# One block of attention-weighting matmuls per head instead of two, in a single-core attention and mixture-of-experts kernel

## The chip, the cores and the metric

The kernel runs on one core of one Trainium2 chip, in one launch. The metric is device time in microseconds, the median of three executions; lower is better. Beside it there is the profile of one execution, taken by the hardware profiler. Engines are named as the profile names them: PE is TensorE (matmuls and transposes), PEld its weight loads, DVE is VectorE, ACT is ScalarE, POOL is GpSimd, and SP is the queue that issues most of attention's DMAs.

## The reference, cut to what matters

```
x: (8, 256, 512); ctx: (8, 256, 128) serves as keys and as values
q = layernorm(x)                       # 32 query heads of 16, 8 key heads of 16
scores  = q . k / 4                    # each key head serves 4 query heads
weights = softmax(scores, axis=keys)
x = x + (weights . v)
x = x + moe_ffn(layernorm(x))          # 8 experts, top 2, and one shared expert
```

The change is in the attention. The mixture of experts takes the larger part of the time, and no line of it is touched.

## The kernel before

**Turns and slots.** Attention goes through the eight batches in order, one *turn* each (turns 0 to 7 below). A turn goes through the eight key heads k, and for each through the two halves of its 256 keys or queries (tc = 0 and 1). That gives 16 *slots*, numbered 2k + tc. Two slots make a *pair*, which belongs to one head: the even slot is tc = 0, the odd one tc = 1. Every engine runs its own instruction list written in this order, and semaphores hold them together.

**What PE does in a slot**, in this order (`turn` of the tensor block):

- S (L868, `score`): the scores of this batch for head k and key half tc, two matmuls of 512 columns into `ps_score[:, tc]`. It waits until the exponential of the slot two back has been taken (`exp_done`).
- M0 (L856, `score_for_max`): scores of the *next* batch, laid out with queries on the partitions, so that their row maxima can be taken; two matmuls of 256 columns into bank 0 of `ps_max`. It waits for `max_taken` of the reduction that last read this bank, one slot earlier.
- W (L881, `weigh`): probabilities times values, of head k - 1, key half tc. Four products, each into 32 columns of the array, add into `ps_out[:, k % 2]`. They are fp32, and the trace shows each as two matmul records, so 8 for a slot. For k = 0 it is head 7 of the batch before.
- M1: as M0, into bank 1 of `ps_max`.
- a *job*, in nine of the 16 slots: slot 0 `max_b` and slot 8 `max_a` (L830, transposes of the split maxima), slots 1 and 3 `query_0` and `query_1` (L821), slot 4 `key` (L825), slots 6 and 7 `out_b0` and `out_b1`, slots 12 and 13 `out_a0` and `out_a1` (L836). They share the bank `ps_job`, and each waits until the job before it has been read out.

**What DVE does in a slot**: a reduction of M0's bank and one of M1's (L578, R0 and R1 below), then its part of the job: `q_rest` (L564) for a query, `k_rest` (L571) for a key, a copy to `max_rows` (L608), or a reciprocal and a product (L615, L620) for an output. After slots 7 and 15 it splits the maxima it has gathered into two bf16 parts (L595, L597, `split_max`); the job of the slot that follows waits for them. In turn 6 its slots 1 to 6 hold also a `bn_stats` (L671); in turn 0 the steps of a reciprocal square root.

**What ACT does**: in each slot the exponential of S (L504); at the start of slots 2, 6, 10 and 14 a copy of `ps_out` to SBUF (L497), which waits for `weighted`; for the query and key jobs the first bf16 part (L466, L472). W of an even head waits in its first half for `out_copied`, because it overwrites what that copy reads.

**The last two turns.** Turn 7 has no next batch, so no M0 and M1; from slot 8 on, PE has instead four transposes for the router (L921, `router_turn`), all of them through one bank that DVE reads out with a copy (L713).

Of the kernel before, what the change touches and what calls it, by code (L numbers as in the profile page):

```python
# [19 lines left out]
B, S, E = 8, 256, 512  # L20
KV, G, D = 8, 4, 16
# [3 lines left out]
ST = S // P  # L25
# [57 lines left out]
def each_batch(eng, body):  # L83

    body(0, 0)
    with eng.Fori(1, 4, 2) as i:
        body(i, 1)
        body(i + 1, 2)  # L90
    for b in (5, 6, 7):
        body(b, b)
# [46 lines left out]
def attention(nc, x_res, ident, ident_bf, ln2, x, ctx512, q_scr, k_scr, xg, sh, sl, shared_src, gate_w, exps):  # L139
# [8 lines left out]
    with ExitStack() as ctx:  # L148
        def sb(name, shape, dt=F32):
            return ctx.enter_context(nc.sbuf_tensor(name, shape, dt))  # L150

        def psum(name, shape, dt=F32):
            return ctx.enter_context(nc.psum_tensor(name, shape, dt))

        def sem(name):
            return ctx.enter_context(nc.semaphore(name))
# [18 lines left out]
        v_aug = sb("v_aug", [P, 2, ST, KV, 32])  # L175
# [3 lines left out]
        probs = sb("probs", [P, 2, ST, G, S])  # L179
# [16 lines left out]
        ps_out = psum("ps_out", [P, 2, S])  # L196
# [21 lines left out]
        xn_ready = [sem(f"xn_ready{i}") for i in range(ST)]  # L218

        names = [job for _, job, _ in JOBS]  # L220
        job_done = {j: sem("done_" + j) for j in names}
        job_read = {j: sem("read_" + j) for j in names if not j.startswith("out")}
# [15 lines left out]
        exp_done = sem("exp_done")  # L238
        weighted = sem("weighted")
# [26 lines left out]
        def _(sp):  # L266
# [6 lines left out]
            def write_parts(b, n):  # L273

                if n >= 1:
                    write_queries(b, n)
                sp.wait_ge(k_split, b + 1)
                for part, _, term, times in K_RUNS:
                    sp.dma_start(k_scr[bass.ds(b, 1)].rearrange("o p t s -> p (o t) s")[:, term:term + times],
                                 k_part[:, part:part + 1].to_broadcast([P, times, S])).then_inc(parts_written, 16)  # L280
                if n == 0:
                    write_queries(b, n)
# [522 lines left out]
        def _(pe):  # L805
# [33 lines left out]
            def job(slot, b, n):  # L839
                name, away = job_at(slot, n)  # L840
                if name is None:
                    return
                before, b_away = job_before(slot, n)
                bank_free(before, b + b_away)
                do_job(name, b + away, n + away)

            def score_for_max(b, n, k, st, pairs=(0, 1)):

                if st == 0 and k % HALF == 0 and 0 in pairs:
                    pe.wait_ge(stack_ready[k // HALF], 32 * b + 32)  # L850
                for pair in pairs:
                    i, ni = 32 * (b - 1) + 4 * k + 2 * st + pair, 32 * (n - 1) + 4 * k + 2 * st + pair
                    if ni >= 2:
                        pe.wait_ge(max_taken, i - 1)
                    for j in range(2):
                        last = nc.tensor.matmul(ps_max[:, pair, j], q_stack[0:ROWS, n % 2, G * k + 2 * pair + j, st * P:(st + 1) * P],  # L856
                                                k_stack[0:ROWS, n % 2, k, :], start=True, stop=True)
                    last.then_inc(max_scored, 1)

            def score(b, n, k, tc):  # L860

                u, nu = 16 * b + 2 * k + tc, 16 * n + 2 * k + tc
                if tc == 0 and k % HALF == 0:
                    pe.wait_ge(max_sent[k // HALF], 16 * b + 16)
                if nu >= 2:
                    pe.wait_ge(exp_done, u - 1)
                for pair in range(2):
                    last = nc.tensor.matmul(ps_score[:, tc, 2 * pair:2 * pair + 2, :], k_stack[:, n % 2, k, tc * P:(tc + 1) * P],  # L868
                                            q_stack[:, n % 2, G * k + 2 * pair:G * k + 2 * pair + 2, :], start=True, stop=True)
                last.then_inc(scored, 1)  # L870

            def weigh(b, n, k, tc):

                pe.wait_ge(exp_done, 16 * b + 2 * k + tc + 1)
                if k == 0 and tc == 0:
                    pe.wait_ge(v_ready, b + 1)
                if k % 2 == 0 and tc == 0 and 8 * n + k >= 2:

                    pe.wait_ge(out_copied, 4 * b + k // 2)
                for j in range(G):  # L880
                    last = nc.tensor.matmul(ps_out[32 * j:32 * j + 32, k % 2, :], v_aug[:, n % 2, tc, k, :], probs[:, k % 2, tc, j, :],  # L881
                                            start=(tc == 0), stop=(tc == ST - 1))
                if tc == ST - 1:
                    last.then_inc(weighted, 1)

            pe.wait_ge(ident_set, 4)
            for name, b in FIRST_JOBS:
# [2 lines left out]
            for k in range(KV):  # L890
                if k % HALF == 0:
                    pe.wait_ge(stack_ready[k // HALF], 32)
                for st in range(ST):
# [7 lines left out]
                    for j in range(G):  # L901
                        last = nc.tensor.matmul(ps_score[:, st, j], q_stack[0:ROWS, 0, G * k + j, st * P:(st + 1) * P],
                                                k_stack[0:ROWS, 0, k, :], start=True, stop=True)
# [8 lines left out]
            def router_turn(t):  # L912

                pe.wait_ge(token_normed, t + 1)
                if t >= ROUTED_IN_TURN + 2:
                    pe.wait_ge(late_copied, t - ROUTED_IN_TURN - 1)
                elif 1 <= t <= ROUTED_IN_TURN:
                    pe.wait_ge(turned_copied, t)
                bank = router_bank(t)
                for c in range(EC):  # L920
                    last = nc.tensor.transpose(bank[:, c * P:(c + 1) * P], xn[:, t % 2, c * P:(c + 1) * P], ident[:])  # L921
                last.then_inc(token_turned, 1)
# [21 lines left out]
            def router_beside(slot):  # L944
                first = 2 * KV - ROUTED_IN_TURN
                if slot >= first:
                    router_turn(slot - first)
                if slot == first + GROUP + 1:
                    project(0)
                if slot == 2 * KV - 1:  # L950
                    turn_back(0)

            def turn(b, n):
                for k in range(KV):
                    for tc in range(ST):
                        score(b, n, k, tc)
                        if n + 1 < B:
                            score_for_max(b + 1, n + 1, k, tc, (0,))
                        else:
                            router_beside(2 * k + tc)  # L960
                        if k >= 1:
                            weigh(b, n, k - 1, tc)
                        elif n >= 1:
                            weigh(b - 1, n - 1, KV - 1, tc)
                        if n + 1 < B:
                            score_for_max(b + 1, n + 1, k, tc, (1,))
                        job(2 * k + tc, b, n)

            each_batch(pe, turn)
            for tc in range(ST):  # L970
                weigh(B - 1, B - 1, KV - 1, tc)
            router_turn(ROUTED_IN_TURN)
            router_turn(ROUTED_IN_TURN + 1)
            for name, b in LAST_JOBS:
# [745 lines left out]
```

## Time and profile before

| what | value |
|---|---|
| median of 3 runs | 811.13 us (810.96 to 813.06) |
| profiled execution: its span, first to last instruction | 808.1 us |
| the profiled execution's own device time | not listed apart; the span is 3.0 us below the median |
| PE busy over the span | 736.7 us (91%) |
| DVE busy over the span | 475.4 us (59%) |
| attention's turns 0 to 7 | about 54 to 295 us of the span |
| mean granted clock of TensorE | 0.994 of full |

Busy shares are means over stages with different limits. For this change the turns have to be looked at by themselves, and in them the order of single instructions.

### The profile page before, as it was taken

Reading aid. Unit: us, or ns where it says so; the run is one execution under the profiler, and the core shown is the slowest. Engines: PE = TensorE matmul, PEld = TensorE weight load, DVE = VectorE, ACT = ScalarE, POOL = GpSimd, SP = SyncE. Lnnn points to the kernel's source line nnn. Section 1 sums busy time; section 2 is a strip of 40 time slices with the busy share of each in tenths; the row PEclk is TensorE's granted clock in tenths of the full one; section 3 lists DMA queues with packets and bytes.
Section 4 is the critical chain, followed back from the end, with each engine's and each line's share of the span. In section 5 each row is a group of like instructions: output and inputs, shape, how many; then the busy total and the mean of one; then the engine's idle time right before and its main releaser. Section 6 shows DMA issues by size and latency. Waiting matters only on the chain. (4 is left out here: it accounts for less than half of the span.)

```text
span 808.1 us, 15620 instructions
## 1 busy us (share of the span) xinstructions
PE 736.7 (91%) x4924; PEld 559.9 (69%) x4925; DVE 475.4 (59%) x963; ACT 272.6 (34%) x398; POOL 318.8 (39%) x323
## 2 busy tenths in 40 slices
PE   1569999999999986899999999999999999699996
PEld 1223444444443344889999999999999999699995
DVE  6998898898899873753443333333333333255554
ACT  1016666666666742232312222222222221111120
POOL 3345345345354412722563166267071500222221
PEclk9999999999999998999999999999999999999999
DMA  8894566667696503651344487677376521234333
GB/s 308 208 301 145 144 174 201 164 177 217 152 291 164 147 1 102 192 166 78 162 147 152 120 251 221 202 246 224 142 224 195 172 84 41 79 95 127 121 125 105
DMA packets 115477, 132.64 MB, mean 164 GB/s; under 512 B 6032, under 2 KB 88464, under 8 KB 115440
## 3 DMA queue, kind: packets, MB, share of 16 engines
q1 hardware_dynamic: 90000, 72.12, 30.7%
q0 software_dynamic: 25440, 60.04, 24.2%
q8 instruction: 22, 0.36, 0.2%
q14 instruction: 15, 0.12, 0.1%
HBM read 82.85 MB, written 49.02 MB: 163 GB/s over the span
## 5 line engine op out<-in xcount | busy, mean ns | idle before, releaser
L504 ACT ACTIVATE probs<-ps_score 128x1024 f32<-128x1024 f32 x128 | 131.1, 1024 | 101.2 <-PE ps_score L868 100.1
L578 DVE TENSOR_REDUCE maxes<-ps_max 128x2 f32<-128x512 f32 x224 | 149.6, 685 | 12.6 <-PE ps_max L856 10.0
L1429 DVE TENSOR_TENSOR hiddena<-ps_ua,gateda 128x352 f32<-128x352 f32 x55 | 28.8, 524 | 172.5 <-ACT gateda L1386 172.5
L856 PE MATMUL ps_max<-k_stack,q_stack 96*128 96x256 bf16 x448 | 87.9, 278 | 6.6 <-DVE maxes L578 3.1
L856 PEld LDWEIGHTS ps_max<-k_stack,q_stack 96*128 96x128 bf16 x448 | 33.7, 97 | 83.9 <-DVE maxes L578 36.3
L1027 POOL TENSOR_TENSOR w_lowa<-stagea,w_higha 128x1408 fp32r<-128x1408 f32 (+2 forms) x32 | 81.4, 2544 | 23.8 <-DMA w_higha<-in_L_ffn_w_gate_dram 23.1
L1386 ACT ACTIVATE gateda<-ps_ga 128x352 f32<-128x352 f32 x55 | 25.6, 465 | 181.0 <-PE ps_ua L1562 181.0
L881 PE MATMUL ps_out<-probs,v_aug 128*32 128x256 f32 x1024 | 81.8, 393 | 4.2 <-ACT out_t L497 4.2
L868 PE MATMUL ps_score<-q_stack,k_stack 98*128 98x512 bf16 x256 | 78.1, 386 | 1.5 <-DVE maxes L583 1.3
L1390 ACT ACTIVATE h_higha<-ps_ha 128x384 fp32r<-128x384 f32 x55 | 27.1, 492 | 102.8 <-PE ps_ha L1571 102.8
L1362 POOL DMA_INDIRECT y_inb<-y_sorted,slots x32 | 30.4, 951 | 74.0 <-DVE resultb L1467 68.5
L403 POOL TENSOR_TENSOR x_res<-x_res,out_norm 128x256 f32<-128x256 f32 (+1 forms) x32 | 23.5, 741 | 77.5 <-DVE out_norm L620 77.5
L1562 PE MATMUL ps_ga<-w_higha,x_higha 128*128 x156 | 53.6, 344 | 0.0
L1580 PE MATMUL ps_ya<-w_higha,h_higha 128*128 (+1 forms) x117 | 49.6, 424 | 1.6 <-DVE h_lowa L1433 1.4
L1562 PE MATMUL ps_ua<-w_higha,x_higha 128*128 x156 | 50.3, 323 | 0.0
L1562 PE MATMUL ps_ga<-w_higha,x_lowa 128*128 x156 | 50.3, 322 | 0.0
L1562 PE MATMUL ps_ua<-w_higha,x_lowa 128*128 x156 | 50.3, 322 | 0.0
L1562 PE MATMUL ps_ga<-w_lowa,x_higha 128*128 x156 | 50.2, 322 | 0.0
L1562 PE MATMUL ps_ua<-w_lowa,x_higha 128*128 x156 | 50.0, 321 | 0.0
L1517 DVE COPY to_sorta<-ps_ya 128x512 f32<-128x512 f32 x39 | 27.0, 692 | 34.3 <-PE ps_ya L1580 34.3
L1580 PE MATMUL ps_ya<-w_higha,h_lowa 128*128 (+1 forms) x117 | 46.0, 394 | 0.0
L1580 PE MATMUL ps_ya<-w_lowa,h_higha 128*128 (+1 forms) x117 | 45.9, 393 | 0.0
(224 smaller groups left out, 1672.0 us busy)
## 6 DMA issues: line engine op xcount, KB each, us to landing
q_stack<-q_scr SPq DMA_DIRECT2D x16, 768.0 KB, 6.0
x_sorted<-zero SPq DMA_DIRECT2D x8, 1280.0 KB, 8.9
x_ina<-x_sorted SPq DMA_DIRECT2D x39, 256.0 KB, 2.7
y_sorted<-to_sorta SPq DMA_DIRECT2D x39, 256.0 KB, 2.1
q_scr<-q_part SPq DMA_DIRECT2D x8, 768.0 KB, 3.6
stagea<-in_L_ffn_w_gate_dram POOLq DMA_DIRECT2D x8, 704.0 KB, 4.9
stagea<-in_L_ffn_w_up_dram POOLq DMA_DIRECT2D x8, 704.0 KB, 5.5
w_higha<-in_L_ffn_w_gate_dram POOLq DMA_DIRECT2D x8, 704.0 KB, 5.8
```

What stands on the lines that cost most here:

```text
L504: nc.scalar.activation(probs[:, k % 2, tc], ps_score[:, tc], ACT.Exp, scale=SCALE).then_inc(exp_done, 1)
L578: nc.vector.tensor_reduce(maxes[:, k // HALF, st, h:h + 2], ps_max[:, pair], AX_X, ALU.max).then_inc(max_taken, 1)
L856: last = nc.tensor.matmul(ps_max[:, pair, j], q_stack[0:ROWS, n % 2, G * k + 2 * pair + j, st * P:(st + 1) * P], k_stack[0:ROWS, n % 2, k, ...
L868: last = nc.tensor.matmul(ps_score[:, tc, 2 * pair:2 * pair + 2, :], k_stack[:, n % 2, k, tc * P:(tc + 1) * P], q_stack[:, n % 2, G * k + ...
L881: last = nc.tensor.matmul(ps_out[32 * j:32 * j + 32, k % 2, :], v_aug[:, n % 2, tc, k, :], probs[:, k % 2, tc, j, :], start=(tc == 0), sto ...
L1027: self.nc.gpsimd.tensor_tensor(self.part(low, piece), self.staged(k, piece), self.part(high, piece).bitcast(F32), ALU.subtract).then_inc(s ...
L1362: pool.indirect_dma_start(out=y_in[:, par, j], out_offset=None, in_=y[:, :], in_offset=bass.IndirectOffsetOnAxis(ap=slots[:, j, t:t + 1], ...
L1390: nc.scalar.activation(h_high[:], ps_h[:], ACT.Copy).then_inc(h_high_ready, 1)
L1429: nc.vector.tensor_tensor(hidden[:, 0:HID], ps_u[:, 0:HID], gated[:], ALU.mult).then_inc(hidden_ready, 1)
L1517: nc.vector.tensor_copy(y_out[:, ni % 2], ps_y[:]).then_inc(y_read, 1)
L1562: last = nc.tensor.matmul(bank[:, 0:HID], x_part[:, c], w_part(P, cols), start=(c == 0 and k == 0), stop=(c == EC - 1 and k == 2))
L1580: last = nc.tensor.matmul(ps_y[:], h_part[0:rows, c], w_part(rows, cols), start=(first and c == 0 and k == 0), stop=(final and c == HC - 1 ...
```

## The change

`weigh` loses its argument tc. It now does both key halves of a head in one block of eight products (16 records), and it is called only in odd slots, where the second half was. The waits for `v_ready` and `out_copied` come ahead of the block, the two waits for `exp_done` inside it. An even slot is now S, M0, M1, job; an odd slot S, M0, W (both halves), M1, job. The same is done for the last head, behind the turns. The number of matmuls, their operands and the semaphores' counts are the same.

```diff
-            def weigh(b, n, k, tc):
-                pe.wait_ge(exp_done, 16 * b + 2 * k + tc + 1)
-                if k == 0 and tc == 0:
+            def weigh(b, n, k):
+                if k == 0:
                     pe.wait_ge(v_ready, b + 1)
-                if k % 2 == 0 and tc == 0 and 8 * n + k >= 2:
+                if k % 2 == 0 and 8 * n + k >= 2:
                     pe.wait_ge(out_copied, 4 * b + k // 2)
-                for j in range(G):
-                    last = nc.tensor.matmul(ps_out[32 * j:32 * j + 32, k % 2, :], v_aug[:, n % 2, tc, k, :], probs[:, k % 2, tc, j, :],
-                                            start=(tc == 0), stop=(tc == ST - 1))
-                if tc == ST - 1:
-                    last.then_inc(weighted, 1)
+                for tc in range(ST):
+                    pe.wait_ge(exp_done, 16 * b + 2 * k + tc + 1)
+                    for j in range(G):
+                        last = nc.tensor.matmul(ps_out[32 * j:32 * j + 32, k % 2, :], v_aug[:, n % 2, tc, k, :], probs[:, k % 2, tc, j, :],
+                                                start=(tc == 0), stop=(tc == ST - 1))
+                last.then_inc(weighted, 1)
...
-                        if k >= 1:
-                            weigh(b, n, k - 1, tc)
-                        elif n >= 1:
-                            weigh(b - 1, n - 1, KV - 1, tc)
+                        if tc == ST - 1 and k >= 1:
+                            weigh(b, n, k - 1)
+                        elif tc == ST - 1 and n >= 1:
+                            weigh(b - 1, n - 1, KV - 1)
...
-            for tc in range(ST):
-                weigh(B - 1, B - 1, KV - 1, tc)
+            weigh(B - 1, B - 1, KV - 1)
```

## Rows read from the trace of the kernel before

**Rows 1.** Busy time by turn (turns 3, 5, 6): window, length, PE, PEld, DVE, ACT, POOL
```profile
118.23:148.41 30.18, 28.60 (x258) 13.40 (x255) 26.85 (x50) 19.70 (x24) 13.28 (x16) 1.00 0.67 181
...
208.55:238.25 29.70, 28.57 (x258) 13.48 (x255) 26.50 (x50) 19.71 (x24) 15.97 (x18) 1.00 0.88 238
238.25:267.75 29.50, 28.21 (x248) 11.93 (x245) 27.76 (x53) 18.45 (x21) 12.49 (x12) 1.00 0.79 212
```
**Rows 2.** Timeline of a slot without a job: start, length, engine, operation, count
```profile
200.17 0.60 PE L868 MATMUL ps_score<-q_stack,k_stack 98*128 98x512 bf16 x2
...
200.60 0.38 PE L856 MATMUL ps_max<-k_stack,q_stack 96*128 96x256 bf16 x2
...
200.91 0.16 PEld L881 LDWEIGHTS ps_out<-probs,v_aug 128*32 128x32 f32 x8 [0.21 <-issue]
...
201.49 0.39 PE L856 MATMUL ps_max<-k_stack,q_stack 96*128 96x256 bf16 x2
...
201.72 0.60 PE L868 MATMUL ps_score<-q_stack,k_stack 98*128 98x512 bf16 x2
201.92 1.34 DVE L578 TENSOR_REDUCE maxes<-ps_max 128x2 f32<-128x512 f32 x2 [0.20 <-PE ps_max L856]
```
**Rows 3.** Timeline of turn 6, where DVE has work without a gap
```profile
245.40 1.27 DVE L578 TENSOR_REDUCE maxes<-ps_max 128x2 f32<-128x512 f32 x2
...
246.13 0.39 PE L856 MATMUL ps_max<-k_stack,q_stack 96*128 96x256 bf16 x2
...
246.59 0.68 DVE L671 BATCH_NORM_STATS2 stats<-x_res 128x6 f32<-128x512 f32 x1
```
**Rows 4.** Timeline of PE at the end of attention: three W in a row
```profile
292.77 0.60 PE L921 MATMUL ps_max<-ident,xn 128*128 128x128 f32 x4
293.21 0.60 PE L941 MATMUL ps_max<-ident,ctx_cur 128*128 128x128 f32 x4
293.74 1.50 PE L881 MATMUL ps_out<-probs,v_aug 128*32 128x256 f32 x24
295.18 0.66 PE L921 MATMUL ps_max<-ident,xn 128*128 128x128 f32 x4
```
**Rows 5.** Timeline of PE in turn 3: its ends and its waits
```profile
118.23 0.39 PE L856 MATMUL ps_max<-k_stack,q_stack 96*128 96x256 bf16 x2
...
123.74 0.64 PE L881 MATMUL ps_out<-probs,v_aug 128*32 128x256 f32 x8 [0.61 <-ACT out_t L497]
...
128.57 0.44 PE L825 MATMUL ps_job<-ident,ctx_cur 128*128 128x128 f32 x2 [0.34 <-DMA ctx_cur<-in_ctx_dram]
...
136.71 0.28 PE L830 MATMUL ps_job<-ident_bf,max_part 128*32 128x128 bf16 x2 [0.63 <-DVE max_part L597]
...
138.25 0.39 PE L856 MATMUL ps_max<-k_stack,q_stack 96*128 96x256 bf16 x2
...
148.41 0.39 PE L856 MATMUL ps_max<-k_stack,q_stack 96*128 96x256 bf16 x2
```
**Rows 6.** Timeline of a query job in turn 3, PE to ACT to DVE
```profile
126.08 0.60 PE L821 MATMUL ps_job<-ident,xn 128*128 128x128 f32 x4
...
126.72 0.60 ACT L466 ACTIVATE q_part<-ps_job 128x512 bf16<-128x512 f32 x1 [0.53 <-PE ps_job L821]
...
127.44 0.69 DVE L564 TENSOR_TENSOR q_rest<-ps_job,q_part 128x512 f32<-128x512 f32 x1 [0.46 <-ACT q_part L466]
```
**Rows 7.** Timeline of the split of the maxima ahead of slot 8, turn 3
```profile
135.21 1.04 POOL L378 TENSOR_TENSOR xn<-xn,rstd 128x512 f32<-128x512 f32 x1 [0.18 <-POOL xn L375]
135.36 0.92 DVE L595 TENSOR_SCALAR max_part<-maxes 128x32 bf16<-128x32 f32 x1
136.32 0.34 DVE L597 SCALAR_TENSOR_TENSOR max_part<-maxes,max_part 128x32 bf16<-128x32 f32 x1
```
**Rows 8.** Timeline of turn 7: router transposes and the copy that frees their bank
```profile
281.68 0.60 PE L921 MATMUL ps_max<-ident,xn 128*128 128x128 f32 x4
...
282.31 0.69 DVE L713 COPY q_part<-ps_max 128x512 f32<-128x512 f32 x1 [0.40 <-PE ps_max L921]
```

## The prediction

> **What bounds the kernel now.** I read the page for the shares, then busy time by turn, the list of waits, and above all the timelines of PE and DVE in the turns, because the change only reorders PE. By turn the reader should see that PE is busy for 28.6 of 30.2 us and DVE for 26.9 [rows 1]: both are nearly full, so an order that costs PE time or makes DVE late will show at once. No turn hides behind another stage: the router and the experts start only when the turns are over.
>
> In a slot without a job PE goes S, M0, W, M1 with no wait: from start to start S takes 0.43 us, M0 0.31, W 0.58, M1 0.23, sum 1.55, and the next S begins 1.55 after the last. DVE sits idle 0.20 us ahead of its reductions, released by M1 [rows 2]. So PE sets the pace there. In other places something else does: once per turn W waits 0.61 us for ACT's copy of `ps_out`, the key job waits for the DMA of the context, and the job `max_a` waits 0.63 us for DVE's split of the maxima [rows 5].
>
> **What the change removes.** W has another tile shape (32 columns) than its neighbours. Three W in a row take 1.44 us from the first one's start to the next transposes, against 0.58 for one alone, so each W that follows another costs (1.44 - 0.58) / 2 = 0.43 [rows 2, 4]: 0.14 saved. The matmul group ahead of a W takes 0.09 more than the same group ahead of something else (0.53 against 0.44 for transposes, 0.31 against M1's 0.23) [rows 2, 4]: saved once per pair. PE's own work falls by 0.14 + 0.09 = 0.23 us per pair, 1.8 per turn, about 14 over 64 pairs. The wait for `out_copied` goes as well, since that copy is made at the start of the even slot and W now comes in the odd one: 0.6 per turn, 5 in all.
>
> **What it adds.** W was what PE did between M0 and M1, while DVE reduced. Two numbers decide. From M's start to its reduction's start at least 0.43 us pass (201.49 to 201.92) [rows 2]. From a reduction's start to the matmul that may overwrite its bank 0.73 pass (245.40 to 246.13) [rows 3]. A bank of `ps_max` therefore turns round in 1.16 us at best. Back to back, a reduction takes DVE 0.595 (two in 1.19) [rows 3].
>
> Before, M1 to the next M1 is 1.55, over 1.16, and nothing waits. After, M1 of an odd slot stands behind the block, and M1 of the next even slot follows after only M1 0.23 + S 0.43 + M0 0.23 = 0.89. It must wait until 1.16: 0.27 lost, more than the 0.23 gained. A pair without a job comes to 1.16 + M1 0.23 + S 0.43 + M0 0.31 + block 1.01 = 3.14, against 2 x 1.55 = 3.10. I checked the other bank along it: M0 of the odd slot may start 1.16 after M0 of the even slot at the earliest, and it comes at just that time. So +0.05 where a gain of 0.23 seems due.
>
> **A whole turn**, by the same two numbers; I count from M1 of the last slot, and in brackets stands where turn 3 is before [rows 5], or where PE's 1.55 per slot and 0.44 per job put it.
>
> - Slot 0: M1 at 1.16. DVE's split follows R1 (0.43 + 0.73), and `max_b` can go at about 1.6 [1.9]. But the block lands in slot 1: M1 at 3.6 [3.4].
> - `query_0` at 3.8, ACT's copy 0.64 later, `q_rest` 0.63 to 0.72 after that [rows 6], so 5.1. The two reductions of slot 2 begin only at 5.7 and 6.3, and M0 of slot 3 must wait for 5.7 + 0.73 = 6.4, 0.85 late: the out-copy's wait has been exchanged for this one. Block, M1 of slot 3 at 7.7 [7.6].
> - `query_1` at 8.0, `q_rest` at 9.25. PE reaches the key job at 9.3 [9.8, then the DMA's wait], since no W stands ahead of it in slot 4. It waits for `q_rest` to end (10.0) and for the DMA (10.3 as before, or somewhat earlier, as SP's requests follow S of slot 15, which comes earlier against M1). Key at 10.0 to 10.3 [10.34]. PE's earlier arrival buys nothing, and half a W, 0.43, has moved behind this wait.
> - Slots 5 to 7 with two output jobs: M1 of slot 7 at 15.6 [15.5], for a key at 10.0. DVE is through with `out_b1` at 17.27, then the split. Its first instruction takes 0.92 while POOL's multiplication runs [rows 7]; second at 18.2, `max_a` 0.39 later (136.32 to 136.71) [rows 5, 7], at 18.6 [18.48]. Again the even slot arrives early (17.3) and waits, and again half a W comes behind: M1 of slot 9 at 20.6 [20.02].
> - Pair 5 by 3.14: 23.7 [23.1]. Pair 6, whose output jobs fill the gap behind M1, takes as long as before plus 0.05: 27.3 [26.65]. In pair 7 DVE is still behind from `out_a1`, and M0 of slot 15 waits 0.4: M1 at 31.0 [30.18].
>
> So +0.84 per turn with the key at 10.0, and +1.17 at 10.3; I take +0.9. Five turns (1 to 5): +4.5.
>
> Turn 6 has no query and key jobs; DVE bounds its first slots at 1.79. There the late M1 makes DVE wait 0.09 per pair (block's M1 ready 2.48 after R0's start, wanted at 1.79 + 0.595 = 2.39), 0.3 for three pairs, and behind `max_a` it is as above, +0.7: +1.0. Turn 0: from `max_a` on as above, less in front: +0.9. Turn 7: slots 0 to 7 have only S and W and lose two waits of 0.59 for `out_copied`; about -1.1. In slots 8 to 15 router transposes pass through one bank: 0.63 to DVE's copy (281.68 to 282.31) [rows 8] plus 0.75 for that copy and its release is 1.38, while even to odd slot is now 0.87 of PE work: 0.5 lost against 0.23 gained, in the two pairs without output jobs; +0.5. Turn 7: -0.6.
>
> **Sum.** 4.5 + 1.0 + 0.9 - 0.6 = +5.8 us. The profiled span of 808.1 becomes 813.9; the median of the runs lies 3.0 above the span, so 811.1 + 5.8 = 816.9 us.
>
> **Unknown prices.** The split's first instruction lies between 0.17 and 0.98 over the turns; POOL's work moves against it, so each turn can differ by 0.8 either way, 0 to +-3 in all as turns vary. The turnaround of 1.16 is from two places; were it 0.10 shorter or longer, the four critical pairs of a turn would move by about 0.4, 3 us in all.
>
> The row shows the first instruction of the split stretched to 0.92 while POOL runs [rows 7]. By the Trainium skill's page "SBUF — State Buffer" (section "SBUF: two separate sides"), DVE in a two-port mode and GpSimd take one pair of ports by an exclusive lock; that agrees with the row.
>
> **Rivals.**
>
> *Faster: PE's saving is kept.* If PE alone bounds the turns, 64 pairs give 14 us and the waits for `out_copied` up to 5: about 797 with most of both, and 801 with a half of the waits. For it: PE busy 28.6 of 30.2 and no wait in free slots. Against it: the 0.89 that now stand where 1.16 are needed. It decides if a bank's turnaround is 0.89 or less; under 3.10 - 1.98 = 1.12 a pair without a job begins to gain, so that times between 801 and 808 are possible too. Chance 0.17. The rule behind the saving is on the Trainium skill's page "TensorEngine Tiling (Array Packing)", section "Key Properties": changing the tiling mode drains TensorE. The 0.53 against 0.44 agrees [rows 4]; by this rule alone the time would be that 797.
>
> *No change.* The gains in front (out-copy wait gone, S of slot 15 and the DMA earlier) pull the key job to 9.5 and the split runs beside an idle POOL, 0.6 less per turn; net +0.2 per turn, 1 to 2 in all. 811 to 813. Chance 0.22.
>
> *Slower by more.* PE in odd slots delays its own queue: `q_rest` late delays POOL's split of the queries, then SP's writes and the next stack reads. In turn 3 these have several us of cover. If one is used up, S or M0 of slot 0 waits, some 1 us more per turn: 822. Chance 0.06.
>
> **How the numbers follow.** A measurement here tells about 0.3% (2.4 us) from no change. The forecast has 0.55 (813.6 to 820), the larger slowdown 0.06, no change 0.22, faster 0.17. The range takes the forecast and no change, 809 to 821. Slower 0.61, same 0.22, faster 0.17.
>
> **What would show it.** In the profile after: a block of 16 records in about 1.01 us, only in odd slots; a PE wait on `maxes` ahead of M1 in even slots, 0.27 in slot 10; M1 to M1 of odd slots without jobs 3.14 apart; the wait for `out_t` gone; M0 of slot 3 waiting for DVE; the key's and `max_a`'s waits longer (0.7 and 1.3); turns of 30.5 to 31.1 us; DVE idle ahead of R1 in odd slots. The forecast is wrong if even slots' M1 don't wait, or if turns come out under 30.

## The result, and the profile after

The change makes the kernel slower: 823.0 us (median of 4 runs, 822.4 to 823.9) against 812.1 us for the kernel before on the same chip, a ratio of 1.012 (95% interval 1.008 to 1.016). That is +10.9 us, where +5.8 was forecast. The profiled execution took 823.38 us, its span 821.7.

One name first. The prediction calls the turn that begins at 118.23 "turn 3". Counted from the last turn, which is turn 7, it is turn 2. Below, turns are counted so; turns 5 and 6 are named rightly. I put the two traces side by side at M1 of slot 15, where each turn ends.

| end of | before | after | difference | forecast, added up |
|---|---|---|---|---|
| turn 1 | 118.23 | 119.91 | +1.68 | +1.8 |
| turn 2 | 148.41 | 151.15 | +2.74 | +2.7 |
| turn 4 | 208.55 | 214.15 | +5.60 | +4.5 |
| turn 6 | 267.75 | 275.49 | +7.74 | +6.4 |
| turn 7 (first transposes after the last W) | 295.18 | 306.15 | +10.97 | +5.8 |
| router (first expert's transposes, L1550, now L1549) | 314.67 | 327.05 | +12.38 | +5.8 |
| the span | 808.1 | 821.7 | +13.6 | +5.8 |

So over half of the loss is where it was forecast, in turns 0 to 6. The others are turn 7 (+3.2 instead of -0.6), the router (+1.4) and the rest (+1.2). The spans differ by 2.7 us more than the medians. In the executions whose span and time are both on record the time is 1.7 to 1.8 us above the span, so the profiled execution before took about 809.8 us, 2.3 below its median, and the one after lies 0.4 above its own.

Busy time of the three turns that [rows 1] shows before; the third number is the length:

```profile
119.91:151.15 31.24, 27.69 (x258) 14.25 (x255) 25.84 (x49) 19.80 (x23) 13.25 (x16) 1.00 0.67 176
214.15:245.05 30.90, 27.68 (x259) 14.33 (x255) 25.77 (x49) 19.80 (x23) 15.98 (x18) 1.00 0.89 239
245.05:275.49 30.44, 27.21 (x248) 12.85 (x245) 27.38 (x52) 18.65 (x20) 12.48 (x12) 1.00 0.73 195
```

PE has less to do (27.69 us instead of 28.60) and each turn is longer. PE's saving is real, and it turned into waiting. The timeline of PE in a pair without a job, slots 10 and 11 of turn 2, shows where (before: [rows 2]):

```profile
140.67 0.39 PE L856 MATMUL ps_max<-k_stack,q_stack 96*128 96x256 bf16 x2
140.90 0.60 PE L868 MATMUL ps_score<-q_stack,k_stack 98*128 98x512 bf16 x2
141.34 0.91 PE L856 MATMUL ps_max<-k_stack,q_stack 96*128 96x256 bf16 x4
142.08 0.60 PE L868 MATMUL ps_score<-q_stack,k_stack 98*128 98x512 bf16 x2
142.52 0.38 PE L856 MATMUL ps_max<-k_stack,q_stack 96*128 96x256 bf16 x2
142.83 1.07 PE L882 MATMUL ps_out<-probs,v_aug 128*32 128x256 f32 x16
143.83 0.39 PE L856 MATMUL ps_max<-k_stack,q_stack 96*128 96x256 bf16 x2
```

From M1 to M1 of two odd slots 3.16 us pass (140.67 to 143.83), where two slots took 3.10. The block itself takes 1.00 (142.83 to 143.83). The loss stands in the third row. M0 and M1 of the even slot are one group of four records that begins at 141.34, and the next S begins 0.74 later, where a group of four takes 0.44 otherwise (148.53 to 148.97 in slot 14): M1 has waited 0.3 inside the group, 0.27 by the forecast.

The groups of the page say the same over the whole run (busy, mean ns, then idle time ahead and its releaser):

```profile
L578 DVE TENSOR_REDUCE maxes<-ps_max 128x2 f32<-128x512 f32 x224 | 146.0, 683 | 26.2 <-PE ps_max L856 26.2
L856 PE MATMUL ps_max<-k_stack,q_stack 96*128 96x256 bf16 x448 | 84.1, 279 | 17.6 <-DVE maxes L578 10.6
L882 PE MATMUL ps_out<-probs,v_aug 128*32 128x256 f32 x1024 | 69.2, 389 | 0.0
```

Before, W took 81.8 us with waits for ACT's copy of `ps_out`; those are gone. PE's idle time ahead of M0 and M1 has grown from 6.6 to 17.6 us (the part put down to DVE's reductions from 3.1 to 10.6), DVE's ahead of its reductions from 12.6 to 26.2. Neither engine does more; each waits for the other.

The two anchors of turn 2, the key job and `max_a` (before: [rows 5], the waits 0.34 and 0.63):

```profile
130.28 0.44 PE L825 MATMUL ps_job<-ident,ctx_cur 128*128 128x128 f32 x2 [0.72 <-DMA ctx_cur<-in_ctx_dram]
138.70 0.28 PE L830 MATMUL ps_job<-ident_bf,max_part 128*32 128x128 bf16 x2 [1.09 <-DVE max_part L597]
```

PE comes early to both and waits longer, and half a W more stands behind each.

The surprise is at the start of turn 7, here in DVE's, POOL's and PE's timelines:

```profile
276.65 2.28 DVE L595 TENSOR_SCALAR max_part<-maxes 128x32 bf16<-128x32 f32 x1
...
276.56 3.73 POOL L1026 TENSOR_TENSOR shared_low<-sh_stage,shared_high 128x1024 fp32r<-128x1024 f32 x2 [2.24 <-DMA sh_stage<-in_L_ffn_sw_down_dram]
...
279.31 0.37 PE L830 MATMUL ps_job<-ident_bf,max_part 128*32 128x128 bf16 x2 [2.99 <-DVE max_part L597]
...
280.57 1.94 PE L882 MATMUL ps_out<-probs,v_aug 128*32 128x256 f32 x16
```

The split of the maxima, 0.18 us by itself, takes 2.28, because POOL began to split the shared expert's weights 0.09 us ahead of it. `max_b` waits 2.99 us (0.31 before), and after that gap the first block is recorded with 1.94 us instead of 1.07. Busy time by four microseconds shows why; the number behind the last busy time is the granted clock:

```profile
276.00:280.00 4.00, 1.01 (x5) 0.26 (x4) 3.93 (x6) 1.02 (x1) 3.37 (x2) 0.90 0.02 9
280.00:284.00 4.00, 4.00 (x34) 1.27 (x36) 3.93 (x19) 2.45 (x3) 0.28 (x1) 0.67 0.07 21
```

PE stood idle, and for part of the next stretch it had the lower of its two levels, 1.2 GHz. Before, POOL's same instruction began at 269.58, and DVE's split had run from 268.91 to 269.09, so they missed each other.

### The profile page after: what moved, and what is told of

The parts are those of the page before. It is cut to its first block and busy times, and to the rows that moved or that the text cites. A ratio compares the mean times of both kernels' runs of the same rounds, so it can differ in the third digit from the quotient of the medians.

```text
span 821.7 us, 15632 instructions
## 1 busy us (share of the span) xinstructions
PE 733.4 (89%) x4924; PEld 569.6 (69%) x4925; DVE 474.6 (58%) x963; ACT 273.0 (33%) x398; POOL 318.3 (39%) x323
## 5 line engine op out<-in xcount | busy, mean ns | idle before, releaser
L504 ACT ACTIVATE probs<-ps_score 128x1024 f32<-128x1024 f32 x128 | 129.1, 1024 | 97.1 <-PE ps_score L868 94.8
L578 DVE TENSOR_REDUCE maxes<-ps_max 128x2 f32<-128x512 f32 x224 | 146.0, 683 | 26.2 <-PE ps_max L856 26.2
L856 PE MATMUL ps_max<-k_stack,q_stack 96*128 96x256 bf16 x448 | 84.1, 279 | 17.6 <-DVE maxes L578 10.6
L882 PE MATMUL ps_out<-probs,v_aug 128*32 128x256 f32 x1024 | 69.2, 389 | 0.0
```

What stands on the lines that cost most here:

```text
L504: nc.scalar.activation(probs[:, k % 2, tc], ps_score[:, tc], ACT.Exp, scale=SCALE).then_inc(exp_done, 1)
L578: nc.vector.tensor_reduce(maxes[:, k // HALF, st, h:h + 2], ps_max[:, pair], AX_X, ALU.max).then_inc(max_taken, 1)
```

## The experiments

The theory: a bank of `ps_max` turns round in 1.16 us (M, reduction, M), and the new order leaves 0.89. The rivals: the block costs something by itself or by its distance from the exponentials; half a W behind the anchors is the whole loss; turn 7 lost by the merge itself.

**Is it DVE's turnaround?** Both kernels with shorter reductions. They read the maxima over half of the keys only, and so leave out half of that computation.

```diff
-  ... nc.vector.tensor_reduce(maxes[:, k // HALF, st, h:h + 2], ps_max[:, pair], AX_X, ALU.max) ...
+  ... nc.vector.tensor_reduce(maxes[:, k // HALF, st, h:h + 2], ps_max[:, pair, :, 0:S // 2], AX_X, ALU.max) ...
```

> Kernel before with row maxima taken over 128 of the 256 keys only (half of the keys is left out of the maxima), so that a reduction occupies DVE for about 0.33 instead of 0.60 us and a bank of ps_max turns round in about 0.89 instead of 1.16. Theory A (PE sets the pace of the kernel before in free slots): free slots stay at 1.55 us; it gains only where DVE was behind (max_a, turn 6), 1 to 1.5 us per turn, so 802 to 806. Theory C (DVE bounds it): slots get shorter than 1.5 us.

> Changed kernel with the same shorter reductions (maxima over half of the keys). Theory A (the merge loses because a bank's turnaround of 1.16 does not fit into the 0.89 between M1 of an odd and M1 of an even slot): with a turnaround near 0.89 the waits for maxes in even slots vanish, a pair without a job takes 2.87 instead of 3.15 us, and this kernel is faster than the kernel before with short reductions by 5 us or more: about 796 to 801. Theory B (the merge loses for another reason, as W's place behind the waits of the key and max_a jobs): it stays 5 us or more slower than the kernel before with short reductions.

The kernel before with short reductions takes 813.8 us (ratio 1.002, 1.000 to 1.005), the changed kernel with them 806.9 (ratio 0.993, 0.990 to 0.995, always to the unaltered kernel before). Both times lie above the ranges expected (802 to 806, and 796 to 801); the difference between the two kernels, 7.0 us in the merge's favour, is on the side of theory A.

The totals say less than they seem to. In turns 1 to 5 the order of before gains almost nothing from a reduction of 0.42 instead of 0.69 (150.6 us against 150.8), since PE sets its pace: a slot still takes 1.55 us. In turn 6, where DVE bounds the first slots, a gain was due, but there S of slot 0 waits for a DMA, here in PE's timeline:

```profile
238.96 0.60 PE L868 MATMUL ps_score<-q_stack,k_stack 98*128 98x512 bf16 x2 [3.00 <-DMA q_stack<-max_rows]
```

After that gap the granted clock is 0.50 over 240 to 244, and turn 6 takes 33.8 us, against 27.15 in the changed kernel with short reductions, where S has no such wait. That one turn holds 6.65 of the 7.0 us. The sign is read better from turns 2 to 5, where S doesn't wait for a DMA. With full reductions the merge lengthens them from 120.0 to 125.1 us together, with short ones it shortens them from 119.7 to 118.4: 1.3 us lost per turn against 0.3 gained. The same pair of slots in the changed kernel with short reductions:

```profile
138.90 0.39 PE L856 MATMUL ps_max<-k_stack,q_stack 96*128 96x256 bf16 x2
139.13 0.60 PE L868 MATMUL ps_score<-q_stack,k_stack 98*128 98x512 bf16 x2
139.57 0.64 PE L856 MATMUL ps_max<-k_stack,q_stack 96*128 96x256 bf16 x4
140.04 0.60 PE L868 MATMUL ps_score<-q_stack,k_stack 98*128 98x512 bf16 x2
```

The group of four takes 0.64, not 0.91, and M1 to M1 of the odd slots is 2.89 (138.90 to 141.79): 0.21 below the 3.10 of before, nearly the 0.23 that PE saves. So it was the turnaround that the pair lost, and the block costs nothing by itself.

**Both S at the start of the even slot.** This should have put enough work between the two M1.

```diff
-                        score(b, n, k, tc)
+                        if tc == 0:
+                            for half in range(ST):
+                                score(b, n, k, half)
```

> Changed kernel with both score blocks S of a pair in the even slot, ahead of M0; the odd slot has M0, the block W, M1. Between M1 of an odd and M1 of an even slot then lie M1 0.23, two S 0.87 and M0 0.23 = 1.33 us, over 1.16. Theory A: no wait for maxes in free pairs, a pair without a job takes 2.88 instead of 3.15, and the turn shortens by about 1 us against the changed kernel: 814 to 817 (1 or 2 lower if the coincidence with POOL in turn 7 goes). Theory B: free pairs stay near 3.15 and the time near 823.

It took 829.5 us (ratio 1.021, 1.018 to 1.023), slower than both. I had looked at bank 1 only:

```profile
143.86 0.39 PE L856 MATMUL ps_max<-k_stack,q_stack 96*128 96x256 bf16 x2
144.09 1.03 PE L868 MATMUL ps_score<-q_stack,k_stack 98*128 98x512 bf16 x4
144.95 0.60 PE L856 MATMUL ps_max<-k_stack,q_stack 96*128 96x256 bf16 x4
146.12 0.39 PE L856 MATMUL ps_max<-k_stack,q_stack 96*128 96x256 bf16 x2 [0.57 <-DVE maxes L578]
146.44 1.07 PE L882 MATMUL ps_out<-probs,v_aug 128*32 128x256 f32 x16
147.45 0.39 PE L856 MATMUL ps_max<-k_stack,q_stack 96*128 96x256 bf16 x2
```

M1 in the even slot waits no more (the group of four is 0.60), but now M0 of the odd slot follows M0 of the even one with only M1 between. It starts 1.17 us after it (144.95 to 146.12) and waits 0.57 for it. The pair is 3.59. The order failed, and it measures the turnaround on the other bank: 1.17. Turns 1 to 6 take 190.9 us together against 187.2 in the changed kernel. The total holds another loss too: in turn 7 DVE's split meets POOL again (L595 takes 1.52 us, `max_b` waits 1.80).

**The block at the head of the odd slot, both S in the even one.** Now 0.46 us of M0 and M1, and then either two S (0.87) or the block (1.00), stand between two uses of either bank.

```diff
-                        score(b, n, k, tc)
+                        if tc == 0:
+                            for half in range(ST):
+                                score(b, n, k, half)
+                        elif k >= 1:
+                            weigh(b, n, k - 1)
+                        elif n >= 1:
+                            weigh(b - 1, n - 1, KV - 1)
...
-                        if tc == ST - 1 and k >= 1:
-                            weigh(b, n, k - 1)
-                        elif tc == ST - 1 and n >= 1:
-                            weigh(b - 1, n - 1, KV - 1)
```

> The changed kernel with both score groups of a pair in the even slot and the 16-record block at the head of the odd slot: scores, scores, M0, M1 and then block, M0, M1. All the work of a pair is the same; between two uses of each ps_max bank there are now over 1.16 us of other matmuls on both sides (0.47 plus two score groups, or 0.47 plus the block). If the turnaround of the banks is what the changed kernel lost, a free pair falls from 3.16 to 2.85 to 2.95 us, a turn to 29.3 to 29.8 us, and the time to 805 to 811 us, below the kernel before. If the merged block costs in itself, or by its distance from the exponentials, the time stays at 818 to 825 us.

807.1 us, ratio 0.991 (0.987 to 0.994): faster than both kernels, with the same merged block. The total and the turns are about as expected (29.7 us in turn 2, from M0 of slot 15 to the next; 29.1 in turn 4, from `max_b` to `max_b`), but the pair without a job isn't:

```profile
137.03 0.61 PE L856 MATMUL ps_max<-k_stack,q_stack 96*128 96x256 bf16 x4
137.47 1.03 PE L868 MATMUL ps_score<-q_stack,k_stack 98*128 98x512 bf16 x4
138.34 0.86 PE L856 MATMUL ps_max<-k_stack,q_stack 96*128 96x256 bf16 x4
139.12 1.07 PE L882 MATMUL ps_out<-probs,v_aug 128*32 128x256 f32 x16
140.13 0.61 PE L856 MATMUL ps_max<-k_stack,q_stack 96*128 96x256 bf16 x4
...
137.46 2.59 DVE L578 TENSOR_REDUCE maxes<-ps_max 128x2 f32<-128x512 f32 x4 [0.18 <-PE ps_max L856]
```

It takes 3.10 (137.03 to 140.13), not 2.85 to 2.95. Where M0 and M1 stand together, R1 queues behind R0: R0 starts at 137.46, R1 0.6 later, so M1 of the even slot can't come before 137.46 + 0.6 + 0.73 = 138.79, and PE is there at 138.57. That eats the 0.23 saved. The gain lies in the pairs with jobs, here in turn 2 between the same M of odd slots. Slot 1 to 3 takes 3.31 us against 4.35 in the changed kernel, 7 to 9 (over `max_a`) 4.17 against 4.77, 13 to 15 3.28 against 3.72, 15 to 1 3.31 against 3.60. Slot 3 to 5, over the key job, gives 1.04 back (5.49 against 4.45), since PE is there so early that it waits 1.46 for the context's DMA; in turn 4 that wait is 0.28. Against the kernel before, the wait for the copy of `ps_out` is gone as well, 0.6 a turn.

**Half a W behind the anchors.** The block in the even slot instead of the odd one: the condition of the call is `tc == 0`.

> The changed kernel with the 16-record block in the even slot instead of the odd. If the loss of a turn is the turnaround of a ps_max bank, the pair of slots stays at 3.14 us, since the even block leaves the second bank's maxima as short a time as the odd one did, on the other side; the two anchored stretches of a turn, to the key and to max_a, change by less than half a block, 0.5 us each. The time is then 820 to 827 us, and 2.5 to 4 us less if the place of half a block before the anchors was what cost turns 0 to 6 their part. If the second slot's place is at fault by something else, the time falls to that of the kernel before, about 812 us.

819.5 us, ratio 1.008 (1.006 to 1.011): just under the 820 to 827 expected if the anchors don't matter, and inside the range 2.5 to 4 us lower if they do. The traces support neither reading cleanly. The mirror image holds: the free pair is 3.16 (181.01 to 184.17, M1 to M1 of the even slots), with M1 waiting now in the odd slot. The time is 3.5 us below the changed kernel's, but by this trace the anchors account for little: `max_b` at the start of turn 6 comes 1.0 us earlier (245.81 against 246.76). Turn 7 is 1.7 us shorter, since POOL and the split don't meet there (L595 takes 0.18 us), and the router's stretch 2.2 shorter, at a mean clock of 1.00 instead of 0.84; behind the router 1.1 are lost again. The 1.0 us is a net sum. Turns 2 to 6 are 2.5 us shorter together (153.0 against 155.6), and the first instruction of the split ahead of `max_a` is 1.4 us shorter in them: it takes 0.26, 0.21 and 0.26 us in turns 2 to 4, against 0.71, 0.64 and 0.73. A wait for ACT's copy of `ps_out` has come back (0.61 in turn 4), and turn 1 is 1.6 longer, with the key job waiting 1.60 for the context's DMA. So the place of half a block, the second rival, isn't separated by this run; by the two traces the whole comes to 1 us net up to turn 6.

**Is it the meeting of DVE and POOL in turn 7?** The changed kernel, with one wait on POOL, so that the shared weights' work of the last turn starts only when the last split of the maxima is done:

```diff
                 if n == B - 1:
+                    pool.wait_ge(max_split, 2 * B)
                     shared_weights(n)
```

> Changed kernel, and POOL's last split of the shared weights in turn 7 waits until DVE's split of the maxima for batch 7 is done. Theory A (one coincidence costs the surplus over the forecast: POOL's instruction starts 0.09 us before DVE's first split instruction and stretches it to 2.28 us, PE then idles 3 us and falls to the lower clock): the stretched instruction is back under 0.3 us, PE's wait for max_b in turn 7 falls from 2.99 to under 0.6, the granted clock stays at 1.00 there, and the time falls by 3 to 4.5 us, to 819 to 820. Theory B (turn 7 loses by the order of PE's work alone): within 1 us of 823.

820.4 us, ratio 1.009 (1.006 to 1.011), and all six runs lie below all four of the changed kernel. Theory A had the direction, but not quite the sizes: it wanted a wait under 0.6 us and 819 to 820. L595 takes 0.18 us again, and `max_b` waits 0.88 instead of 2.99:

```profile
276.09 0.18 DVE L595 TENSOR_SCALAR max_part<-maxes 128x32 bf16<-128x32 f32 x1
...
276.58 2.37 POOL L1026 TENSOR_TENSOR shared_low<-sh_stage,shared_high 128x1024 fp32r<-128x1024 f32 x1 [2.82 <-DVE max_part L597]
276.65 0.27 PE L830 MATMUL ps_job<-ident_bf,max_part 128*32 128x128 bf16 x2 [0.88 <-DVE max_part L597]
```

From `max_b` to the first transposes after the last W there are now 25.61 us (26.84 without the wait), and TensorE's clock stays at full there. So the meeting costs 3.3 us by the traces, 2.1 for `max_b` being late and 1.2 for the clock. The medians differ by 2.6 us, on two chips whose kernels before differ by 0.3. From the first expert's transposes to the end this trace is 1.9 us longer than the changed kernel's (496.5 against 494.6); the cause of that stays open.

**The merge in turn 7 alone.** The kernel before, with the merged block only for `n == B - 1`:

```diff
+                        merged = n == B - 1
+                        if merged and tc == ST - 1 and k >= 1:
+                            weigh_both(b, n, k - 1)
```

> The kernel before with the 16-record block in the last turn alone; turns 0 to 6 keep the 8-record block in each slot. By the prediction's terms the last turn gains 1.1 us in its first eight slots and loses 0.5 in the others: a time 0.6 us below the kernel before, a ratio of 0.999 (0.997 to 1.001). If the 3.2 us that turn 7 lost in the changed kernel came from the merge itself, the time is about 3 us above the kernel before, a ratio of 1.004. If it came from where that turn fell against the shared weights' split on POOL, the row of L595 takes 0.2 us here, or, where POOL's split starts ahead of it again, over 2 us.

811.7 us, ratio 1.000 (0.998 to 1.003). No loss. From `max_b` to the end of the turn it takes 25.61 us, the same as in the kernel with POOL's wait, against 25.72 before. So the merge itself gains 0.1 in that turn; what the changed kernel lost there was the meeting. To the first router transpose, slot 8's, it is 9.49 us against 10.67 (-1.18, forecast -1.1). From there it is 16.12 against 15.05 (+1.07, forecast +0.5).

## Why the prediction missed, step by step

- **What bounds the kernel: right.** Both engines nearly full, PE ahead by little. With reductions of half the length turns 1 to 5 of the kernel before stay as long as they were, and PE's own saving only shows once DVE is quick enough.
- **What PE saves: right.** 0.23 per pair was forecast. With short reductions the pair falls from 3.10 to 2.89, so 0.21. The block took 1.00, forecast 1.01.
- **The turnaround of 1.16: right.** It measures 1.17 on bank 0 in one experiment, and the pair without a job is 3.16 where 3.14 was forecast.
- **The turn, place by place** (turn 2, from M1 of slot 15): M1 of slot 1 at 3.60 (forecast 3.6), slot 3 7.95 (7.7), key 10.37 (10.0 to 10.3), slot 7 15.99 (15.6), `max_a` 18.79 (18.6), slot 9 20.76 (20.6), slot 11 23.92 (23.7), slot 13 27.52 (27.3), slot 15 31.24 (31.0). Each is within 0.4, and none is early; the key is just past the upper end. The term "+0.9 per turn" was too small: turn 1 cost 0.90, turns 2 and 4 1.06 each, turn 3 1.80, turn 5 1.20, together 6.0 where 4.5 was forecast. In turn 3 DVE begins R0 of slot 0 0.34 us late, behind its split. That gap was in the trace of before too, under "issue". After the change it moves M0 of slot 1, hence `query_0` and its `q_rest`. PE meets the key job at the usual place and waits 0.71 for `q_rest`; the key is at 10.88, against 10.17 before. A delay of DVE that had been partly hidden was now on the path, and I had treated one turn as the pattern of all. The row of before (DVE), then the one of after (PE):

```profile
150.32 1.29 DVE L578 TENSOR_REDUCE maxes<-ps_max 128x2 f32<-128x512 f32 x2 [0.34 <-issue]
```

```profile
162.03 0.43 PE L825 MATMUL ps_job<-ident,ctx_cur 128*128 128x128 f32 x2 [0.71 <-DVE q_rest L564]
```

- **Turn 6: right,** +0.94 for a forecast +1.0. **Turn 0** together with turn 1: +1.68 for +1.8.
- **Turn 7, "-0.6": wrong.** It was +3.2. The two halves of its slots had the right signs, but the second costs twice the forecast, which makes it -0.1 without the meeting (turn 7 merged alone). Ahead of them `max_b` came 2.1 us late, and PE's lower clock cost another 1.2.
- **The bound of the split's first instruction, "between 0.17 and 0.98 over the turns": wrong,** and this is the step that failed. I had its lengths from turns 1 to 6 only. At the start of turn 0 the trace of before has this (DVE and POOL, timeline):

```profile
50.08 3.27 DVE L595 TENSOR_SCALAR max_part<-maxes 128x32 bf16<-128x32 f32 x1
...
50.13 3.17 POOL L1027 TENSOR_TENSOR shared_low<-sh_stage,shared_high 128x1408 fp32r<-128x1408 f32 x1
```

The split is held until POOL's instruction is over, whichever that is. Where the first instruction is short, the second can be the held one: in turn 3 of before L595 takes 0.17 us and L597 0.95. In [rows 7] the end of L595 is 136.28 and POOL's 136.25; here 53.35 and 53.30; in the changed kernel 278.93, and POOL's first of two, 2.34 long, ends at 278.90. The bound is thus the length of POOL's longest instruction near it, 3.2 us. The prediction said that POOL's work moves against the split, and priced that with POOL's shortest company. By the Trainium skill's page "SBUF — State Buffer" (section "SBUF: two separate sides") the one that starts first has the shared ports for the whole instruction. These ends agree with it, and read with POOL's row of 3.17 us it would have given the bound. That POOL was the first there isn't shown at 50.08, where DVE's recorded start is 0.05 us ahead. In turn 7 the held split cost 3.3 us by the traces, where the prediction allowed a turn 0.8.
- **What wasn't in the sum:** the router. Its stretch takes 19.49 us before and 20.90 after, with a mean granted clock of 0.91 and 0.84. It isn't bound to the change; in the other kernels it goes with the clock too. The same stretch, from the end of turn 7 to the first expert, first in the kernel with the block in the even slot:

```profile
302.59:321.32 18.73, 10.34 (x81) 6.04 (x77) 11.73 (x39) 5.32 (x10) 2.31 (x5) 1.00 0.00 0
```

and in the kernel with the block at the head of the odd slot:

```profile
290.28:311.24 20.96, 12.98 (x80) 8.04 (x77) 12.08 (x39) 5.43 (x10) 2.30 (x5) 0.84 0.00 0
```

Of the median's miss of 5.1 us (10.9 against 5.8) the meeting with POOL is 2.6 by the medians of the experiment that takes it away, and 3.3 by the traces. The larger loss in turns 0 to 6 is 1.3 and turn 7's second half 0.5, by the traces. With the 3.3 the sum is whole; with the 2.6 some 0.7 is left, about the size of what the router's clock and the spread of the runs can do, and it stays open. Without the meeting the time is 820.4, which is 0.4 above the forecast's 813.6 to 820 and within the range of 809 to 821.

The rivals "faster" and "no change" assumed that the turnaround is quick enough or that the anchors move forward; neither happened. "Slower by more" named 822, near the 823.0 that came, but by a wait of S or M0 of slot 0 for its DMA in every turn. In turns 1 to 7 of the changed kernel S waits for no DMA, so that this number is near is chance. That the cover can be used up is shown by the 3.00 us in the kernel before with short reductions.

## What to carry to other kernels

When two engines pass a buffer back and forth and both are nearly full, work out the turnaround of each bank, and check every order of the work against it for each bank and for the queue in front of the other engine. Merging two blocks saved 0.23 us per pair and lost more in one place, and gained 5 us on the kernel before with the same block in another place. When a short instruction can be held by a neighbour's, its upper bound is the neighbour's longest instruction, looked for over the whole trace and not only in the turns that look alike.

## What the runs showed of the hardware

- A DVE instruction of 0.18 us on SBUF was held for 2.28 and 3.27 us, to within 0.05 us of the end of a POOL subtraction. By the recorded starts POOL was 0.09 us ahead in the first case and 0.05 us behind in the second. DVE's reductions, which read PSUM, show no such stretch: none of the 224 takes over 694 ns before, or over 693 after.
- Around a PE gap of 3 us the granted clock fell, to a mean of 0.67 in four microseconds, and a block recorded with 1.07 us elsewhere took 1.94. After the DMA wait of 3.00 us with short reductions it was 0.50 over four microseconds. In the router's stretch the same work takes 18.7 us at a mean clock of 1.00 and 20.6 to 21.0 us at 0.82 to 0.84.
- PE's work may fall by 0.9 us a turn while the turn grows by 1.1: busy time alone gave the wrong sign here.
